# Convolution sequence with attention: the two inner column products as split f32r products

## The diff under test

The inner products take both factors split in two f32r parts: a rounded one (hi) and the rest (lo). Each f32 matmul of products 0 and 1 becomes three f32r matmuls, hi by hi, hi by lo and lo by hi. ScalarE rounds the two planes of inner terms in one copy, GpSimd subtracts to get the rest. VectorE no longer signals TensorE but ScalarE. The inner terms have two buffers instead of four, as have their parts. Weights are split once per layer: ScalarE rounds them and VectorE takes the rest. The end products stay as they were.

```diff
-        weight = [sb(f"weight{l}", [128, 3 * TERMS, 128]) for l in range(L)]
-        mid_terms = [sb(f"mid_terms{b}", [128, 2, PLANE]) for b in range(DEPTH)]
+        weight = [sb(f"weight{l}", [128, 6, 128]) for l in range(L)]
+        w_hi = [sb(f"w_hi{l}", [128, 6, 128], f32r) for l in range(L)]
+        w_lo = [sb(f"w_lo{l}", [128, 6, 128], f32r) for l in range(L)]
+        mid_terms = [sb(f"mid_terms{b}", [128, 2, PLANE]) for b in range(2)]
+        mid_hi = [sb(f"mid_hi{b}", [128, 2, PLANE], f32r) for b in range(2)]
+        mid_lo = [sb(f"mid_lo{b}", [128, 2, PLANE], f32r) for b in range(2)]
...
             def product(t, m, bank, fresh=False):
-                terms, l = (mid_terms if m < 2 else end_terms)[buffer(t)], t.layer
+                l, b = t.layer, two(t)
+                if m < 2:
+                    pairs = ((w_hi[l], mid_hi[b]), (w_hi[l], mid_lo[b]), (w_lo[l], mid_hi[b]))
+                else:
+                    pairs = ((weight[l], end_terms[buffer(t)]),)
                 for row in (1, 0, 2):
                     o0, o1 = max(0, 1 - row), H - max(0, row - 1)
-                    mm = nc.tensor.matmul(
-                        bank[:, o0 * HALF:o1 * HALF], weight[l][:, 3 * m + row, :],
-                        terms[:, m % 2, (o0 + row - 1) * HALF:(o1 + row - 1) * HALF],
-                        start=fresh and row == 1, stop=row == 2, skip_group_check=True)
+                    for k, (w, terms) in enumerate(pairs):
+                        mm = nc.tensor.matmul(
+                            bank[:, o0 * HALF:o1 * HALF], w[:, 3 * (m % 2) + row, :],
+                            terms[:, m % 2, (o0 + row - 1) * HALF:(o1 + row - 1) * HALF],
+                            start=fresh and row == 1 and k == 0, stop=row == 2 and k == len(pairs) - 1,
+                            skip_group_check=True)
                 return mm
...
             def begin(t):
-                pe.wait_ge(mid_formed, number(t) + 1)
+                pe.wait_ge(mid_ready, number(t) + 1)
...
@@ ScalarE
                     nc.scalar.activation(middle[:, n % 2, :], taps[:, 1, :], ACT.Copy).then_inc(w_gathered, 1)
+                    act.wait_ge(w_formed, n + 1)
+                    nc.scalar.activation(w_hi[l][:, r:6:3, :], halves[:, n % 2], ACT.Copy).then_inc(w_rounded, 1)
...
+            def round_middle(t):
+                after(act, sum_done, t.back(2))
+                act.wait_ge(mid_formed, number(t) + 1)
+                nc.scalar.activation(mid_hi[two(t)][:, :, :], mid_terms[two(t)][:, :, :], ACT.Copy).then_inc(
+                    mid_rounded, 1)
...
                 if joint:
                     joint_relu(slot)
+                if near is not None:
+                    round_middle(near)
                 if cur is not None:
                     copy_first(cur)
...
@@ VectorE
-                    nc.vector.scalar_tensor_tensor(weight[l][:, r, :], outer, 0.5, half_middle, ALU.mult, ALU.add)
-                    nc.vector.scalar_tensor_tensor(weight[l][:, 3 + r, :], outer, 0.5, half_middle, ALU.mult,
-                                                   ALU.subtract).then_inc(w_ready, 1)
+                    nc.vector.scalar_tensor_tensor(halves[:, n % 2, 0], outer, 0.5, half_middle, ALU.mult, ALU.add)
+                    nc.vector.scalar_tensor_tensor(halves[:, n % 2, 1], outer, 0.5, half_middle, ALU.mult,
+                                                   ALU.subtract).then_inc(w_formed, 1)
+                    dve.wait_ge(w_rounded, n + 1)
+                    nc.vector.tensor_tensor(w_lo[l][:, r:6:3, :], halves[:, n % 2],
+                                            w_hi[l][:, r:6:3, :].bitcast(f32), ALU.subtract).then_inc(w_ready, 1)
...
             def form_middle(t):
-                after(dve, sum_done, t.back(DEPTH))
+                after(dve, mid_ready, t.back(2))
...
@@ GpSimd
+            def rest_middle(t):
+                pool.wait_ge(mid_rounded, number(t) + 1)
+                nc.gpsimd.tensor_tensor(mid_lo[two(t)][:, :, :], mid_terms[two(t)][:, :, :],
+                                        mid_hi[two(t)][:, :, :].bitcast(f32), ALU.subtract).then_inc(mid_ready, 1)
...
+                if near is not None and not joint:
+                    rest_middle(near)
                 if joint:
                     joint_begin(slot)
+                if near is not None and joint:
+                    rest_middle(near)
+                if joint:
                     joint_end(slot)
```

More of the change, by code:

```diff
@@ L148, in conv_seq_kernel @@
 def conv_seq_kernel(nc, x, conv_w, conv_b, ih_w1, ih_b1, ih_w2, ih_b2, hh_w1, hh_b1, hh_w2, hh_b2, out):
-    f32 = mybir.dt.float32
+    f32, f32r = mybir.dt.float32, mybir.dt.float32r
     ALU, ACT, AX = mybir.AluOpType, mybir.ActivationFunctionType, mybir.AxisListType
@@ L175, in conv_seq_kernel @@
         at = 0
-        for name, size in (("identity", 128), ("middle", 256), ("outer", 128),
+        for name, size in (("identity", 128), ("middle", 256), ("halves", 512), ("outer", 128),
                            ("half_middle", 128), ("conv_b", 128), ("w1", 128), ("w2", GATES * 2 * R),
@@ L182, in conv_seq_kernel @@
         identity, outer, half_middle = (pieces[k] for k in ("identity", "outer", "half_middle"))
+        halves = pieces["halves"].rearrange("p (b m o) -> p b m o", b=2, m=2)
         middle = pieces["middle"].rearrange("p (b o) -> p b o", b=2)
@@ L233, in conv_seq_kernel @@
         w_gathered = sem("w_gathered")
+        w_formed = sem("w_formed")
+        w_rounded = sem("w_rounded")
         w_ready = sem("w_ready")
+        mid_rounded = sem("mid_rounded")
+        mid_ready = sem("mid_ready")
         prep_link = sem("prep_link")
@@ L563, in prepare @@
                     taps = prep_ps[:, n % 2, 0:384].rearrange("p (k o) -> p k o", k=3)
-                    nc.scalar.activation(weight[l][:, 6 + r, :], taps[:, 2, :], ACT.Copy)
-                    nc.scalar.activation(weight[l][:, 9 + r, :], taps[:, 0, :], ACT.Copy)
+                    nc.scalar.activation(weight[l][:, r, :], taps[:, 2, :], ACT.Copy)
+                    nc.scalar.activation(weight[l][:, 3 + r, :], taps[:, 0, :], ACT.Copy)
                     nc.scalar.activation(middle[:, n % 2, :], taps[:, 1, :], ACT.Copy).then_inc(w_gathered, 1)
+                    act.wait_ge(w_formed, n + 1)
+                    nc.scalar.activation(w_hi[l][:, r:6:3, :], halves[:, n % 2], ACT.Copy).then_inc(w_rounded, 1)
             def hidden_state(m):
@@ L690, in _ @@
             first = Task(None, 0, 0)
+            round_middle(first)
             form_edges(first)
@@ L721, in prepare @@
                     dve.wait_ge(w_gathered, n + 1)
-                    nc.vector.tensor_tensor(outer, weight[l][:, 6 + r, :], weight[l][:, 9 + r, :], ALU.add)
+                    nc.vector.tensor_tensor(outer, weight[l][:, r, :], weight[l][:, 3 + r, :], ALU.add)
                     nc.vector.tensor_scalar(half_middle, middle[:, n % 2, :], 0.5, None, ALU.mult).then_inc(prep_link, 1)
                     dve.wait_ge(prep_link, n + 1)
-                    nc.vector.scalar_tensor_tensor(weight[l][:, r, :], outer, 0.5, half_middle, ALU.mult, ALU.add)
-                    nc.vector.scalar_tensor_tensor(weight[l][:, 3 + r, :], outer, 0.5, half_middle, ALU.mult,
-                                                   ALU.subtract).then_inc(w_ready, 1)
+                    nc.vector.scalar_tensor_tensor(halves[:, n % 2, 0], outer, 0.5, half_middle, ALU.mult, ALU.add)
[4 more added lines that the diff above has]
+                                            w_hi[l][:, r:6:3, :].bitcast(f32), ALU.subtract).then_inc(w_ready, 1)
             def seed(t):
@@ L743, in form_middle @@
             def form_middle(t):
-                apart(dve, t)
-                after(dve, sum_done, t.back(DEPTH))
+                after(dve, mid_ready, t.back(2))
                 if not t.layer:
@@ L750, in form_middle @@
                 even, odd = source(t)
-                rows = mid_terms[buffer(t)][:, :, :].rearrange("p m (h j) -> p m h j", h=H)
+                rows = mid_terms[two(t)][:, :, :].rearrange("p m (h j) -> p m h j", h=H)
                 nc.vector.tensor_tensor(rows[:, 0], even, odd, ALU.add)
@@ L935, in set_scales @@
                 nc.gpsimd.tensor_copy(state[:, lane(t), 2, :], joint_ones[:, 0:L]).then_inc(scales_set, 1)
+            def rest_middle(t):
+                pool.wait_ge(mid_rounded, number(t) + 1)
+                nc.gpsimd.tensor_tensor(mid_lo[two(t)][:, :, :], mid_terms[two(t)][:, :, :],
+                                        mid_hi[two(t)][:, :, :].bitcast(f32), ALU.subtract).then_inc(mid_ready, 1)
             def step(slot):
+                near = present(slot.back(-1))
                 own, joint = own_passes(present(slot.back(2))), joint_members(slot)
@@ L946, in step @@
                     gate_end(kind, t)
+            rest_middle(Task(None, 0, 0))
             pool.wait_ge(consts_set, 8)
```

## What the kernel has to compute

```python
for idx in range(L):                                   # L = 8
    x = relu(conv3x3(x, conv_w[idx]) + conv_b[idx])    # (32, 128, 28, 28)
    seq = x.mean((-2, -1))
    h, c = dsu(seq, h, c)                              # gates from two small linear layers
    if idx != 0:
        k = k * dsu(k, h[0], c[0])[0]                  # h, c of image 0 gate all images
        v = v * dsu(v.mean((-2, -1)), h[0], c[0])[0][..., None, None]
        w = softmax(einsum('bc,btc->bt', seq, k) / sqrt(C))
        x = x + einsum('bt,btchw->bchw', w, v)
    k, v = append(k, seq), append(v, x)
return x
```

## Baseline

| | |
|---|---|
| median of 3 runs | 2358.77 us (2357.74 to 2360.29) |
| the profiled execution's own time | 2355.43 us |
| its span in the profile | 2353.6 us |
| mean granted TensorE clock | 0.966 of full speed |
| TensorE busy (PE) | 2210.2 us, 94% |
| VectorE busy (DVE) | 1723.5 us, 73% |
| ScalarE busy (ACT) | 579.8 us, 25% |
| GpSimd busy (POOL) | 298.7 us, 13% |
| share of conv matmuls (line 424) in the chain that ended last | 78% |

### Profiler output for the unedited kernel

One profiled execution on the slowest core, in us unless ns is written; L12 is line 12 of the kernel. 1 busy time (PEld: TensorE's weight loads), 2 busy tenths in 40 slices (PEclk: granted clock), 3 DMA queues, 4 the chain that ended last, 5 costly groups with the idle time before them and its releaser, 6 DMA issues.

```text
span 2353.6 us, 29124 instructions
## 1 busy us (share of the span) xinstructions
PE 2210.2 (94%) x7673; PEld 1324.8 (56%) x7673; DVE 1723.5 (73%) x3653; ACT 579.8 (25%) x1814; POOL 298.7 (13%) x845
## 2 busy tenths in 40 slices
PE   5689889999999999999999999999999999999875
PEld 3445455655555565655555565555555565555542
DVE  2234467878778778778778778788778778788765
ACT  2222222222222222222222222222222222222211
POOL 0011110111111111111011111111011111111101
PEclk8789899999999999999999999999999999999987
DMA  2000000000000000000000000000000000000000
GB/s 76 27 8 7 7 0 15 14 14 14 14 14 7 14 7 14 14 14 14 14 14 7 7 13 14 14 14 14 14 14 7 7 14 14 14 7 8 7 7 14
DMA packets 11417, 30.99 MB, mean 13 GB/s; under 512 B 2090, under 2 KB 2164, under 8 KB 11380
## 3 DMA queue, kind: packets, MB, share of 16 engines
q1 hardware_dynamic: 11380, 30.55, 3.8%
HBM read 17.70 MB, written 12.85 MB: 13 GB/s over the span
## 4 chain that ended last, share of the span: by engine, by line
PE 83%; issue 7%; DVE 4%; POOL 3%; ACT 2%; POOLq 0%; SPq 0%; ACTq 0%; DMA 0%; DVEq 0%
PE conv_ps L424 78%; PE side_ps L455 2%; PE side_ps L503 2%; DVE hist_all L810 1%; DVE x_out L810 1%; PE side_ps L495 1%; POOL factor L915 1%; POOL state L924 1%; POOL state L926 1%; ACT hist_all L657 1%; PE side_ps L480 1%; DVE conv_ps L733 0%; DVE products L783 0%; ACT end_terms L639 0%; ACT first_product L620 0%
## 5 line engine op out<-in xcount | busy, mean ns | idle before, releaser
L424 PE MATMUL conv_ps<-mid_terms,weight 128*128 128x378 f32 (+1 forms) x3072 | 1076.9, 497 | 21.6 <-DVE mid_terms L753 9.2
L424 PE MATMUL conv_ps<-end_terms,weight 128*128 128x378 f32 (+1 forms) x3072 | 1067.0, 497 | 26.9 <-DVE conv_ps L733 26.9
L424 PEld LDWEIGHTS conv_ps<-mid_terms,weight 128*128 128x128 f32 x3072 | 585.1, 193 | 423.0 <-issue 27.3
L424 PEld LDWEIGHTS conv_ps<-end_terms,weight 128*128 128x128 f32 x3072 | 573.4, 193 | 390.3 <-issue 51.4
L810 DVE SCALAR_TENSOR_TENSOR hist_all<-hist_all,factors (+1 forms) x672 | 698.1, 1039 | 61.2 <-DVE hist_all L810 32.8
L657 ACT ACTIVATE hist_all<-conv_ps,conv_bias 128x784 f32 (+1 forms) x224 | 204.6, 914 | 657.0 <-PE conv_ps L424 411.3
L733 DVE TENSOR_TENSOR conv_ps<-first_product,conv_ps 128x392 f32<-128x392 f32 x256 | 144.9, 566 | 182.4 <-PE conv_ps L424 182.3
L620 ACT ACTIVATE first_product<-conv_ps 128x392 f32<-128x392 f32 x256 | 127.3, 497 | 599.7 <-PE conv_ps L424 585.9
L904 POOL TENSOR_TENSOR taken<-joint_gates 128x56 f32<-128x56 f32 x68 | 48.8, 718 | 1627.6 <-ACT joint_gates L611 1627.6
L810 DVE SCALAR_TENSOR_TENSOR x_out<-hist_all,factors,x_out 128x784 f32<-128x784 f32 x224 | 231.7, 1034 | 5.8
L759 DVE TENSOR_TENSOR end_terms<-hist_all 128x728 f32 (+1 forms) x224 | 203.9, 910 | 5.5 <-issue 5.5
(11 more groups left out here) (81 smaller groups left out, 863.4 us busy)
## 6 DMA issues: line engine op xcount, KB each, us to landing
x_in<-in_x SPq DMA_DIRECT2D x32, 392.0 KB, 3.0
out<-x_out SPq DMA_DIRECT2D x32, 392.0 KB, 2.4
hist_all<-in_L_conv_conv_w SPq DMA_DIRECT2D x8, 576.0 KB, 3.9
hist_all<-in_L_conv_ih_w SPq DMA_DIRECT2D x1, 48.0 KB
hist_all<-in_L_conv_hh_w SPq DMA_DIRECT2D x1, 48.0 KB
hist_all<-in_L_conv_ih_w SPq DMA_DIRECT2D x1, 16.0 KB
hist_all<-in_L_conv_hh_w SPq DMA_DIRECT2D x1, 16.0 KB
w<-in_L_conv_ih_b SPq DMA_DIRECT2D x1, 1.5 KB
```

Source lines behind the costliest of these rows:

```text
L424: mm = nc.tensor.matmul(bank[:, o0 * HALF:o1 * HALF], weight[l][:, 3 * m + row, :], terms[:, m % 2, (o0 + row - 1) * HALF:(o1 + row - 1) * ...
```

## Expected

TensorE was taken to bound the kernel; 0.55 us less per task over about 250 tasks saves 138 us and weight preparation adds 8: 2359 - 138 + 8 = 2229 us. Predicted 2228 us, range 2140 to 2310.

## Measured

The kernel now needs 7.4% more time.

The changed kernel takes 2530.61 us (median of 4 runs, 2529.88 to 2534.3); the kernel before took 2358.26 us beside it. The ratio is 1.0736, 95% interval 1.0717 to 1.0755: slower by 7.4%, where 2228 us had been forecast.

What follows compares the result with a forecast made beforehand.

Steps and rivals of the forecast that it cites:

- TensorE bounds the kernel before: Steady stretch of the kernel before: TensorE busy 596.4 of 600 us, VectorE 482, ScalarE 155, GpSimd 78.
- f32r runs as one record near one column per cycle: Inner products on TensorE: 18 f32r products at 0.165 to 0.19 us replace 12 records, gaining 0.4 to 0.85 us per task.
- ScalarE's copy of 784 columns: ScalarE, once per task: the added copy takes about as long as its relu of 914 ns, on a mostly idle engine.
- DVE forms nothing more: VectorE, per task: no added work, so 6.7 us remain, leaving little for its waits at 7.4 us per task.
- its slack (5 us): GpSimd's 784-column subtraction per task: some 5 us of slack, since the terms are formed more than a slot ahead.
- the milder way to lose: GpSimd's wide subtraction slows VectorE past 8.3 us per task; no time given, no chance of its own, all slower outcomes 0.14.
- all slower outcomes: Whole kernel: chance 0.14 that the change makes it slower, against 0.81 for faster and 0.05 for same.
- A time per task near 7.75 us: Steady stretch: TensorE waits again for seed or scores, so the gain is 0.55 us per task, 138 us over about 250.
- Weight preparation costs some 8 us: Thin first slices: preparing the weights adds some 8 us to the kernel's time.
- f32r at two cycles per column: Inner products on TensorE: 18 products take 5.75 us instead of 3.83, time near 2840 us; no chance of its own.

## Afterwards

### Why the prediction was wrong

The main cause, shown: the change puts a subtraction of 784 columns per task on GpSimd, and VectorE's operations with two SBUF inputs can't run beside it. TensorE then waits for VectorE: 142 us from 600 to 1800 us, where it was 7 before, while neither TensorE nor VectorE waited for the subtraction itself. VectorE's busy time rose from 1724 to 2059 us, and with the subtraction cut to two columns and every matmul and signal kept, it was 1732 us and the kernel took 2259 us instead of 2531. The same subtraction added alone to the kernel before, with nobody waiting for it, made 2557 us of 2358; a GpSimd fill of 1.73 us in its place, which reads nothing, left 2356 us. The change is thus a gain of 99 us (f32r and all that goes with it, without the wide subtraction) and a loss of 271 us by that subtraction.

The steps of the prediction:

- TensorE bounds the kernel before, with VectorE next (482 of 600 us): right.
- f32r runs as one record near one column per cycle, at 0.165 to 0.19 us a product: right. From 1204.27 to 1207.11 us of the changed kernel 17 such records start, one every 0.178 us; at that rate 18 take 3.2 us where 12 f32 records of 0.32 us took 3.8. Their weight loads of 188 ns overlap the matmuls and start as often; whether they or the columns hold the 0.178 us is open. The Trainium skill, page "FP8 and Floating Point Precision", section "TensorE Precision Notes", counts four passes for true FP32; the two f32 records of a product here take 0.64 us against 0.178 us for its one of f32r, a factor of 3.6, near that.
- ScalarE's copy of 784 columns, about as long as its relu, on a mostly idle engine: right. It takes 857 ns, and ScalarE is busy for 31% of the span.
- "DVE forms nothing more", so it stays at 6.7 us per task: this is the step that failed. VectorE forms nothing more, but beside GpSimd it needs 8.0 us (535 us for 67 tasks). The prediction gave GpSimd's subtraction its slack (5 us) and looked at who waits for its result. In the steady stretch nobody did, and that was beside the point: nobody has to wait for an operation to be slowed by it. It named a VectorE slowed past 8.3 us per task as the milder way to lose, gave it no time, and put 0.14 on all slower outcomes. VectorE stayed under that bound at 8.0 us and the kernel still lost, as the waits between VectorE and TensorE come on top.
- A time per task near 7.75 us once TensorE waits for VectorE at times: right for the kernel without the wide subtraction, where 154 seeds in 1200 us make 7.79 us. In the changed kernel it is 8.96 us. The sum itself took 0.55 us as the gain, where 8.33 less 7.75 is 0.58; over 250 tasks that is 7 us and decides nothing.
- Weight preparation costs some 8 us: too small. Without the wide subtraction the steady stretch gains 0.49 us a task, 122 us over about 250 tasks, and the kernel only 99 us, so some 20 us go in the thin start and end, an estimate from these figures. Its ninth seed starts at 196 us where before it was 179; how much of that is weight preparation isn't shown.
- "f32r at two cycles per column" as the strongest way to lose, near 2840 us: did not come.

A second loss comes with the first, and its size was not measured by itself. TensorE waits more, and its granted clock falls at times: 0.98 in the steady stretch of the changed kernel where it was 1.00. With two of three f32r matmuls left out as well, TensorE's share of busy time in that stretch fell from 88% to 75%, its clock to 0.87, and the kernel took 2556 us in spite of 3072 records fewer, some 540 us at 0.178 us each by estimate. TensorE's busy time fell by only 297 us, as the f32 records that were left took 590 ns on average instead of 511. The Trainium skill, page "TensorE: Matmul & The Clock Gate", section "What's actually happening", says that the slower clock is the default and activity lifts it; a stretch of 4 us with no record, followed by one at a mean of 0.52, agrees.

Where else the subtraction could go: with it on VectorE, at 0.97 us per task, the kernel took 2357.85 us, the time of the kernel before, so the gain of the f32r products was used up. ScalarE, busy for a third of the time, was not tried; neither was a place on GpSimd beside VectorE's work on PSUM.

### What to carry to other kernels

Before work goes to GpSimd, ask not only who waits for its result but what VectorE does meanwhile: each GpSimd operation that reads SBUF has to be charged to VectorE when that engine works on two SBUF inputs, up to its full length (1.84 us per task here, of which VectorE lost 1.3). If VectorE is near the limit once the intended gain has come, an operation of 0.97 us on VectorE itself is cheaper than the same one handed to GpSimd. In a trace, look at the maximum beside the median: an unchanged median with a maximum near the sum of two engines' operations (2.72 us here, from 1.04 and 1.84) points to turn-taking and not to slower work.

### What the runs showed of the hardware

- A GpSimd subtraction of 784 f32 columns takes 1.83 to 1.86 us in most cases, and up to 2.7 us when VectorE came first; VectorE's history updates of 1.035 us then take up to 2.72 us.
- A GpSimd fill of 1960 columns takes 1.73 us and delays nothing on VectorE (1724.8 us busy, 1723.5 without it).
- Even a VectorE operation on two columns pays: 158 ns on average before, 485 ns when the subtraction was added to the kernel before and started early in the slot. One with an operand in PSUM doesn't: in that run the seed took 556 to 572 ns, though 75 of 256 seeds started while GpSimd subtracted.
- One f32r matmul of 378 or 392 columns costs 0.178 us at the full clock, with its weights loaded anew each time.
- Less work on TensorE brought a lower clock and no time: 0.843 and 2556 us against 0.943 and 2531 us.
